# Moving a small subtraction from VectorE to GpSimd, and folding epsilon into the layer norm's statistics, in a two-layer graph attention kernel

**Profile.** The page is one execution under the profiler, slowest core; times in us unless marked ns, Lnnn a source line. Parts: engine busy times, 40 slices in busy tenths (PEclk is TensorE's granted clock), DMA queues, the critical chain, the costliest instruction groups (busy, mean ns, idle before and its releaser), DMA issues.

```text
span 158.5 us, 4087 instructions; the slowest of 8 cores (156.4 to 158.5 us)
## 1 busy us (share of the span) xinstructions
PE 134.8 (85%) x1252; PEld 123.2 (78%) x1252; DVE 111.2 (70%) x271; ACT 95.3 (60%) x284; POOL 86.8 (55%) x122
## 2 busy tenths in 40 slices
PE   5669999999999999999999998998899995966300
PEld 5569999989999799998889896987777874945100
DVE  0073577008775097069998899899999999979581
ACT  3456667866699716974579554866473857531430
POOL 2004103842488986985273499865865969352161
PEclk9999998889999999999999999999999999697855
DMA  4999999400000000000000000010001010100112
GB/s 128 232 315 244 335 309 308 141 0 6 0 0 0 6 0 0 6 0 0 0 4 2 0 6 0 4 50 0 4 4 50 4 52 0 52 4 0 48 50 100
DMA packets 4052, 9.77 MB, mean 62 GB/s; under 512 B 448, under 2 KB 1984, under 8 KB 4032
## 3 DMA queue, kind: packets, MB, share of 16 engines
q1 hardware_dynamic: 4032, 9.52, 19.4%
HBM read 7.95 MB, written 1.57 MB: 60 GB/s over the span
## 4 chain that ended last, share of the span: by engine, by line
PE 49%; DVE 18%; issue 11%; ACT 11%; POOL 4%; DMA 4%; DVEq 1%; POOLq 0%; SPq 0%; ACTq 0%
PE banks L472 33%; DVE weights L975 6%; ACT probs L692 6%; DMA x_in<-xt 4%; PE banks L537 3%; PE banks L524 3%; PE banks L514 3%; PE banks L615 2%; PE banks L620 2%; POOL prod L1142 1%; DVE mix L1019 1%; DVE neg_max L897 1%; DVE sum L1035 1%; DVE sum L918 1%; PE banks L598 1%
## 5 line engine op out<-in xcount | busy, mean ns | idle before, releaser
L975 DVE SCALAR_TENSOR_TENSOR weights<-banks,pqw,clip 128x128 f32<-128x128 f32 x96 | 26.2, 340 | 1.5 <-PE banks L598 1.5
L692 ACT ACTIVATE probs<-masked,neg_max 128x128 f32<-128x128 f32 x48 | 18.7, 393 | 8.3 <-DVE neg_max L897 8.2
L1128 POOL TENSOR_TENSOR probs<-probs,rden 128x768 f32<-128x768 f32 x8 | 11.8, 1470 | 18.6 <-DVE rden L904 18.0
L472 PE MATMUL banks<-xT,w_q 128*128 128x256 f32 x108 | 16.8, 307 | 2.9 <-DVE xT L376 2.9
L472 PEld LDWEIGHTS banks<-xT,w_q 128*128 128x128 f32 x108 | 15.7, 214 | 3.4 <-issue 3.4
L1142 POOL TENSOR_TENSOR prod<-th,const 128x768 f32<-128x768 f32 x8 | 15.0, 1879 | 3.0 <-ACT th L735 2.9
L472 PE MATMUL banks<-xT,w_k 128*128 128x256 f32 x108 | 16.4, 301 | 0.0
L472 PE MATMUL banks<-w_h,x1T 128*128 128x384 f32 x72 | 14.4, 344 | 1.0 <-DVE x1T L840 1.0
L472 PEld LDWEIGHTS banks<-xT,w_k 128*128 128x128 f32 x108 | 15.2, 208 | 0.0
L472 PE MATMUL banks<-w_g,x1T 128*128 128x384 f32 x72 | 15.1, 359 | 0.0
L472 PE MATMUL banks<-w_v,xT 128*128 128x384 f32 x72 | 14.7, 353 | 0.0
(11 more groups left out here) (110 smaller groups left out, 316.2 us busy)
## 6 DMA issues: line engine op xcount, KB each, us to landing
x_res<-xn SPq DMA_DIRECT2D x4, 384.0 KB, 9.1
y<-x_res SPq DMA_DIRECT2D x8, 192.0 KB, 1.9
weights<-wqk SPq DMA_DIRECT2D x3, 384.0 KB, 6.6
x_in<-xt SPq DMA_DIRECT2D x3, 384.0 KB, 8.0
w_stage<-wts SPq DMA_DIRECT2D x2, 576.0 KB, 9.7
weights<-wts SPq DMA_DIRECT2D x2, 576.0 KB, 6.2
const<-cst SPq DMA_DIRECT2D x1, 592.0 KB, 9.1
x_in<-xt SPq DMA_DIRECT2D x1, 387.0 KB, 5.6
```

The costliest lines, as they stand in the source:

```text
L472: last = te.matmul(dst, left(a, kt), right(b, kt), start=(kt + n == 0 and not begun), stop=(kt == KT - 1 and n == 2))
L692: last = act.activation(probs0[:, k % 2, b, j * P:(j + 1) * P], masked[:, k % 2, n, :], ACT.Exp, bias=neg_max[:, k % 2, n:n + 1], accum_ou ...
L975: last = dve.scalar_tensor_tensor(out=weights[:, g % 2, n, :], in0=src[:, i * P:(i + 1) * P], scalar=pqw[:, g % 2, 0, n:n + 1], in1=clip[: ...
L1128: pool.tensor_tensor(probs, probs, per_head(rden0[:], P), ALU.mult).then_inc(s_norm, 1)
```

**Old kernel.**

- time, median of 3 runs: 159.99 us (159.47 to 163.6)
- time of the profiled execution: 159.99 us
- its span on the slowest core (core 3): 158.5 us
- busy: TensorE matmul, VectorE, ScalarE, GpSimd: 134.8, 111.2, 95.3, 86.8 us
- busy of 20 us in each stretch 60-80, 80-100, 100-120, 120-140: TensorE: 19.87, 19.26, 18.39, 17.19 us
- the same: VectorE: 13.71, 18.46, 18.68, 18.47 us
- the same: GpSimd: 12.98, 13.76, 13.14, 14.54 us
- additions of epsilon (GpSimd, 16): 4.1 us
- low halves of q and w (VectorE, 8): 5.1 us

**Task.**

```python
def _layernorm(x, axis=-1, eps=1e-05):
    m = jnp.mean(x, axis=axis, keepdims=True)
    v = jnp.var(x, axis=axis, keepdims=True)
    return (x - m) / jnp.sqrt(v + eps)

# layer 0: 6 heads of 64, scores masked with adj
ctx = softmax(q @ k.T / sqrt(64) + bias) @ v
x = _layernorm(x + ctx @ Wf + bf)

# layer 1: 12 heads of 32
h = einsum('bnd,ade->bane', x, W)
th = tanh(h)
attn = th @ w_src + swap(th @ w_dst)
attn = where(attn >= 0, attn, 0.2 * attn)
attn = softmax(where(~adj, -999, attn))
f = elu(attn @ h + b)
gate = sigmoid(x @ H_w.T + H_b)
x = _layernorm(x + gate * f + (1 - gate) * x)
```

**Patch.** The step `qwlo` moves from VectorE's list to GpSimd's, as a plain `tensor_tensor` subtraction; the other steps keep their order. Each row of statistics grows from 6 to 9 numbers. The last three are written once at the start as a third triple (0, 0, D x eps), or D x eps/4 for the second norm; the aggregation over nine numbers then returns the variance with epsilon in it. The addition of epsilon on GpSimd, its semaphores and its tiles go.

```diff
+STATS = 9
 "DVE": (all eight ("qwlo", k) are taken out of the list)
 "POOL":
-        ("norm", 5), ("hb", 1), ("rows", 0), ("x_res", 3), ("rows", 1), ("prod", 2), ("rstd0", 3), ("norm", 6),
-        ("ex", 0), ("rstd0", 4), ("hb", 2), ("rows", 2), ("prod", 3), ("norm", 7), ("rstd0", 5), ("hb", 3),
-        ("rstd1", 0), ("prod", 4), ("ex", 1), ("rows", 3), ("hb", 4), ("rstd0", 6), ("prod", 5), ("ex", 2),
-        ("rows", 4), ("rstd1", 1), ("hb", 5), ("rows", 5), ("rstd0", 7), ("prod", 6), ("rstd1", 2), ("ex", 3),
-        ("hb", 6), ("prod", 7), ("rows", 6), ("ex", 4), ("rstd1", 3), ("rows", 7), ("hb", 7), ("ex", 5), ("rstd1", 4),
-        ("rstd1", 5), ("rstd1", 6), ("rstd1", 7),
+        ("norm", 5), ("qwlo", 0), ("hb", 1), ("rows", 0), ("qwlo", 1), ("x_res", 3), ("rows", 1), ("prod", 2),
+        ("rstd0", 3), ("norm", 6), ("ex", 0), ("rstd0", 4), ("qwlo", 2), ("hb", 2), ("rows", 2), ("prod", 3),
+        ("norm", 7), ("rstd0", 5), ("hb", 3), ("rstd1", 0), ("prod", 4), ("qwlo", 3), ("ex", 1), ("rows", 3),
+        ("hb", 4), ("rstd0", 6), ("prod", 5), ("qwlo", 4), ("ex", 2), ("rows", 4), ("rstd1", 1), ("qwlo", 5),
+        ("hb", 5), ("rows", 5), ("rstd0", 7), ("prod", 6), ("rstd1", 2), ("ex", 3), ("hb", 6), ("qwlo", 6),
+        ("prod", 7), ("rows", 6), ("ex", 4), ("qwlo", 7), ("rstd1", 3), ("rows", 7), ("hb", 7), ("ex", 5),
+        ("rstd1", 4), ("rstd1", 5), ("rstd1", 6), ("rstd1", 7),
...
-        stats0 = sb("stats0", [P, GRAPHS, 6])
+        stats0 = sb("stats0", [P, GRAPHS, STATS])
...
+            dve.memset(stats1[:, :, 6:8], 0.0)
+            dve.memset(stats1[:, :, 8], D * LN_EPS / 4).then_inc(s_eps, 1)
...
-                    dve.bn_stats(stats0[:, k, :], sum0[:, k % 2, :]).then_inc(s_st0, 1)
+                    dve.bn_stats(stats0[:, k, 0:6], sum0[:, k % 2, :]).then_inc(s_st0, 1)
                 elif name == "mv0":
...
                     dve.bn_aggr(mv0[:, k, :], stats0[:, k, :]).then_inc(s_mv0, 1)
...
-                    low(lo[:, :, :, 0:QUARTER], pqw[:, k % 2, 1:3, :].rearrange("p i (r t) -> p i r t", r=THIRDS),
-                        hi[:, :, :, 0:QUARTER]).then_inc(s_qwlo, 1)
...
+            pool.memset(stats0[:, :, 6:8], 0.0).then_inc(s_eps, 1)
+            pool.memset(stats0[:, :, 8], D * LN_EPS).then_inc(s_const, 1)
...
-                pool.tensor_tensor(ve, mv[:, 1:2], eps[:], ALU.add).then_inc(made_ve, 1)
-                if not_seen(made_ve, n):
-                    pool.wait_ge(made_ve, n)
-                pool.tensor_tensor(rstd, ve, minus_half[:], ALU.pow).then_inc(made_rstd, 1)
+                pool.tensor_tensor(rstd, mv[:, 1:2], minus_half[:], ALU.pow).then_inc(made_rstd, 1)
...
+                elif name == "qwlo":
+                    if not_seen(s_qwhi, 2 * k + 2):
+                        pool.wait_ge(s_qwhi, 2 * k + 2)
...
+                    pool.tensor_tensor(lo[:, :, :, 0:QUARTER], pqw[:, k % 2, 1:3, :].rearrange("p i (r t) -> p i r t", r=THIRDS),
+                        hi[:, :, :, 0:QUARTER].bitcast(F32), ALU.subtract).then_inc(s_qwlo, 1)
```

More of the change, by code:

```diff
@@ L116 @@
         ("mask", 4), ("mask", 5), ("max", 4), ("max", 5), ("sum0", 2), ("sd", 0), ("rden0", 4), ("vout", 4),
-        ("stats0", 2), ("mv0", 2), ("wlog", 0), ("rden0", 5), ("qwlo", 0), ("sd", 1), ("clo", 3), ("wlog", 1),
-        ("qwlo", 1), ("x1lo", 2), ("vout", 5), ("e", 0), ("e", 1), ("e", 2), ("sum0", 3), ("stats0", 3), ("clo", 4),
-        ("mask", 6), ("max", 6), ("mv0", 3), ("sd", 2), ("mask", 7), ("wlog", 2), ("rden1", 0), ("max", 7),
[6 rows of a table removed]
-        ("mv1", 1), ("mixa", 2), ("wlog", 5), ("mixb", 2), ("x1lo", 6), ("clo", 7), ("e", 12), ("qwlo", 5),
[3 rows of a table removed]
-        ("wlog", 7), ("mv1", 3), ("e", 18), ("mixa", 4), ("qwlo", 7), ("f_raw", 5), ("mixb", 4), ("e", 19),
[4 rows of a table removed]
[8 rows of a table added]
+        ("e", 11), ("vout", 7), ("sd", 5), ("mv1", 1), ("mixa", 2), ("wlog", 5), ("mixb", 2), ("x1lo", 6), ("clo", 7),
[8 rows of a table added]
     ],
@@ L214, in graph_layers @@
         sd_shift = sb("sd_shift", [P, 2, H1])
-        eps0 = sb("eps0", [P, 1])
-        eps1 = sb("eps1", [P, 1])
         minus_half = sb("minus_half", [P, 1])
@@ L247, in graph_layers @@
         sum0 = sb("sum0", [P, 2, D])
-        stats0 = sb("stats0", [P, GRAPHS, 6])
+        stats0 = sb("stats0", [P, GRAPHS, STATS])
         mv0 = sb("mv0", [P, GRAPHS, 2])
-        ve0 = sb("ve0", [P, GRAPHS])
         rstd0 = sb("rstd0", [P, GRAPHS])
@@ L280, in graph_layers @@
         sum1 = sb("sum1", [P, 2, D])
-        stats1 = sb("stats1", [P, GRAPHS, 6])
+        stats1 = sb("stats1", [P, GRAPHS, STATS])
         mv1 = sb("mv1", [P, GRAPHS, 2])
-        ve1 = sb("ve1", [P, GRAPHS])
         rstd1 = sb("rstd1", [P, GRAPHS])
@@ L300, in graph_layers @@
         s_scaled = sem("bias_q_scaled")
+        s_eps = sem("eps_terms_made")
         s_table = sem("table_loaded")
@@ L334, in graph_layers @@
         s_mv0 = sem("mv0_made")
-        s_ve0 = sem("var_eps0_made")
         s_rstd0 = sem("rstd0_made")
@@ L363, in graph_layers @@
         s_mv1 = sem("mv1_made")
-        s_ve1 = sem("var_eps1_made")
         s_rstd1 = sem("rstd1_made")
@@ L834, in _ @@
             dve.memset(one_hot[:].rearrange("p r e -> p (r e)")[:, 0:THIRDS * HD1:HD1 + 1], 1.0).then_inc(s_hot, 1)
-            dve.memset(eps1[:], LN_EPS / 4)
+            dve.memset(stats1[:, :, 6:8], 0.0)
+            dve.memset(stats1[:, :, 8], D * LN_EPS / 4).then_inc(s_eps, 1)
             dve.memset(minus_one[:], -1.0)
@@ L926, in step @@
                         dve.wait_ge(s_st0, k + 1)
+                    if not_seen(s_const, 4):
+                        dve.wait_ge(s_const, 4)
                     dve.bn_aggr(mv0[:, k, :], stats0[:, k, :]).then_inc(s_mv0, 1)
@@ L1039, in step @@
                         dve.wait_ge(s_sum1, k + 1)
-                    dve.bn_stats(stats1[:, k, :], sum1[:, k % 2, :]).then_inc(s_st1, 1)
+                    dve.bn_stats(stats1[:, k, 0:6], sum1[:, k % 2, :]).then_inc(s_st1, 1)
                 elif name == "mv1":
@@ L1043, in step @@
                         dve.wait_ge(s_st1, k + 1)
+                    if not_seen(s_eps, 2):
+                        dve.wait_ge(s_eps, 2)
                     dve.bn_aggr(mv1[:, k, :], stats1[:, k, :]).then_inc(s_mv1, 1)
@@ L1059, in _ @@
             pool.memset(ident[:], 0.0).then_inc(s_const, 1)
-            pool.memset(eps0[:], LN_EPS).then_inc(s_const, 1)
+            pool.memset(stats0[:, :, 6:8], 0.0).then_inc(s_eps, 1)
+            pool.memset(stats0[:, :, 8], D * LN_EPS).then_inc(s_const, 1)
             pool.memset(minus_half[:], -0.5).then_inc(s_const, 1)
@@ L1066, in _, with norm_terms @@
                                pattern=[[-1, P]], channel_multiplier=1).then_inc(s_const, 1)
-            def norm_terms(mv, ve, rstd, shift, eps, made_mv, made_ve, made_rstd, made_shift, n):
+            def norm_terms(mv, rstd, shift, made_mv, made_rstd, made_shift, n):
                 if not_seen(made_mv, n):
                     pool.wait_ge(made_mv, n)
-                pool.tensor_tensor(ve, mv[:, 1:2], eps[:], ALU.add).then_inc(made_ve, 1)
-                if not_seen(made_ve, n):
-                    pool.wait_ge(made_ve, n)
-                pool.tensor_tensor(rstd, ve, minus_half[:], ALU.pow).then_inc(made_rstd, 1)
+                pool.tensor_tensor(rstd, mv[:, 1:2], minus_half[:], ALU.pow).then_inc(made_rstd, 1)
                 if shift is not None:
@@ L1129, in step @@
                 elif name == "rstd0":
-                    norm_terms(mv0[:, k, :], ve0[:, k:k + 1], rstd0[:, k:k + 1], shift0[:, k:k + 1], eps0,
-                               s_mv0, s_ve0, s_rstd0, s_shift0, k + 1)
+                    norm_terms(mv0[:, k, :], rstd0[:, k:k + 1], shift0[:, k:k + 1], s_mv0, s_rstd0, s_shift0, k + 1)
                 elif name == "prod":
@@ L1153, in step @@
                     pool.tensor_tensor(by_head, by_head, over_heads(bias_1, H1), ALU.add).then_inc(s_h, 1)
+                elif name == "qwlo":
+                    if not_seen(s_qwhi, 2 * k + 2):
+                        pool.wait_ge(s_qwhi, 2 * k + 2)
+                    flat = qw_parts[:, k % 2].rearrange("p i c -> p (i c)")
+                    lo = flat[:, 2 * QUARTER:2 * QUARTER + 2 * QW_ROWS].rearrange("p (i r b) -> p i r b", i=2, r=THIRDS)
+                    hi = qw_parts[:, k % 2, :, 0:QW_ROWS].rearrange("p i (r b) -> p i r b", r=THIRDS)
+                    pool.tensor_tensor(lo[:, :, :, 0:QUARTER], pqw[:, k % 2, 1:3, :].rearrange("p i (r t) -> p i r t", r=THIRDS),
+                        hi[:, :, :, 0:QUARTER].bitcast(F32), ALU.subtract).then_inc(s_qwlo, 1)
                 elif name == "rows":
@@ L1177, in step @@
                 elif name == "rstd1":
-                    norm_terms(mv1[:, k, :], ve1[:, k:k + 1], rstd1[:, k:k + 1],
-                               None if k == LAST else shift1[:, k:k + 1], eps1, s_mv1, s_ve1, s_rstd1, s_shift1, k + 1)
```

(2 more changed lines are left out.)

**Effect.** The kernel now needs 0.56% more time.

| | before | after |
|---|---|---|
| time, median | 160.19 us | 161.12 us |
| ratio, 95% interval | | 1.0056 (1.0029 to 1.0084) |
| profiled execution: time, span | 159.99, 158.5 us | 160.87, 159.3 us |
| busy: TensorE matmul, VectorE, ScalarE, GpSimd | 134.8, 111.2, 95.3, 86.8 us | 134.1, 107.1, 95.1, 84.9 us |

The change makes the kernel a little slower, clear of the measurement's uncertainty, although VectorE gives up 4 us and GpSimd 2 us of busy time.

A forecast was written before the change was run, and what follows sets the result against it. TensorE alone bounds 64 to 80 us, VectorE, TensorE and ScalarE share to 140 us, GpSimd normalizations the end. 159.99 + 1.1 + 0.3 - 1.0 - 0.4 - 0.65 gave about 159.3, stated as 159.0 us; range 157.0 to 160.8 us.

The forecast's parts named there:

- The first low half will stop TensorE for about 1.1 us: First stretch, 64 to 80 us: queued behind GpSimd's multiplication of probs, ready near 69.9 us, stopping TensorE about 1.1 us.
- The other moves cost little; the fourth and the fifth come 0.3 us late: Halves four and five come behind prod on GpSimd, each about 0.3 us later than TensorE wants; 0.3 us in the sum.
- Relieving VectorE gives back 1.0 us: 80 to 140 us: eight subtractions, 5.1 us busy, leave VectorE; 0.5 to 1.5 us back, say 1.0.
- The shorter normalization gives 0.4 us in the middle and 0.65 us at the end: Each GpSimd normalization 0.33 to 0.48 us shorter: 0.4 us in the middle feeding x1, 0.65 us on the end chain.
- Stalls of TensorE are partly made up later: Over the whole kernel: later recovery of TensorE's stalls lowers the forecast from about 159.3 to 159.0 us.
- The slow case: Every low half queues behind a long GpSimd instruction, stopping TensorE 1 us for each of eight graphs, half counting: 163.4 us.

The follow-up runs named there:

- epsilon alone: The whole change with `qwlo` left on VectorE, so only epsilon as the third triple, against the kernel before: ratio 0.9988 (0.9956 to 1.002).

**Why the prediction was wrong.**

159.0 us was forecast, a gain of 1.0 us, in a range of 157.0 to 160.8 us. The kernel took 161.12 us against 160.19 us, 0.56% more (0.29% to 0.84%); two later measurements gave 0.53% and 0.75%.

**Main cause.** Two of the eight low halves now stand in GpSimd's list behind work that is not ready, and TensorE stops for them in stretches where nothing gives it slack: 1.10 us at the first, 0.99 us at the third. With only these two moved to GpSimd, and nothing else changed, the kernel took 2.9% longer, as much as with all eight moved alone (2.5%). With the whole change, but these two placed ahead of the multiplication of probs and of `exp_less_x` in GpSimd's list, both stops vanished and the kernel was 1.07 us faster than the whole change on the same chip (157.67 against 158.74 us), with no difference to the kernel before that could be told (ratio 1.0015, 0.998 to 1.0049; on another chip the same kernel had measured 1.0045, 1.0013 to 1.0078). What the rest of the change gives back, some 1.6 us on a core with a full clock, does not cover what the two stops cost, 2.3 us with all that follows from them.

Step by step:

- *The first low half will stop TensorE for about 1.1 us.* Right: 1.10 us.
- *The other moves cost little; the fourth and the fifth come 0.3 us late.* This is the step that failed. The fourth and fifth were sized well enough in sum, 0.3 us (TensorE waited 0.14 us for the fourth, which it had not done before, and 0.80 instead of 0.66 us for the fifth). The third was overlooked, and it cost 0.99 us. It could have been read from the trace of the kernel before. There VectorE wrote that half at 88.26 us, and TensorE took it at 90.78 us,

```profile
88.94 1.01 POOL L1176 TENSOR_TENSOR exp_less_x<-f_exp,x_res 128x384 f32<-128x384 f32 x1 [1.94 <-ACT f_exp L818]
90.01 0.19 POOL L1072 TENSOR_TENSOR ve<-mv,eps 128x1 f32<-128x1 f32 x1
90.35 0.68 POOL L1075 TENSOR_TENSOR rstd<-ve,minus_half 128x1 f32<-128x1 f32 x1
91.20 0.30 POOL L1079 TENSOR_SCALAR shift<-mv,rstd 128x1 f32<-128x1 f32 x1 [0.17 <-POOL rstd L1075]
```

  while GpSimd, in the place that the change gives it, is free only at 91.45 us. A slot behind these four rows cannot serve a matmul at 90.78 us.
- *Relieving VectorE gives back 1.0 us.* About 0.7 us: from the fourth transposition to the seventh, TensorE needed 24.83 us with the whole change and 25.54 us before (with epsilon alone 25.51 us). Of the 5.1 us that left VectorE, the longest piece, 2.85 us, was spent while TensorE had other work, as forecast.
- *The shorter normalization gives 0.4 us in the middle and 0.65 us at the end.* In the middle 0.5 us, from the first matmul with `w_f` to the first with `gate_rows` (26.91 to 26.41 us), and it came early, ahead of the stops. At the end 0.44 us: from the last reciprocal's start to the end of the last output, 7.28 us before and 6.84 us after. Epsilon alone was worth about 1.1 us on cores with a full clock, close to the 1.05 us of the forecast, but in the time it was 0.9988 (0.9956 to 1.002).
- *Stalls of TensorE are partly made up later* (0.3 us taken off). At full clock hardly: the two stops make the stretches that end with them 1.3 and 1.2 us longer than with the two halves earlier, and the next one 0.2 us shorter. In the time about half was, by a route that the forecast did not have: with the stops gone TensorE lost clock near the end on all eight profiled cores, and of 2.3 us only 1.07 us reached the time.
- *The slow case, in which all eight low halves stop TensorE for 1 us each and half of it counts, gives 163.4 us.* The sum is wrong: 159.99 us and 4.0 us, less the three gains of 2.05 us, make 161.9 us. Two of the eight did stop TensorE for about 1 us each, and on cores at full clock nearly all of it counted.

With the third stop at 1.0 us and the relief at 0.7 us, the sum of the terms stands at 160.6 us, 0.65 us more than before. That is what cores at full clock show: 0.6 us (118.2 against 117.6 us from the first `w_f` matmul to the end), and 0.7 us when the whole change was profiled once more (118.3 us). What is missing from there to the measured 0.9 us lies, as far as is known, in a term that the forecast did not have, TensorE's clock near the end. In one execution of the whole change three cores whose clock fell between 130 and 145 us ended 3.0 us later than those that kept it, and the slowest core sets the time. The fall comes without the change too, on six of eight cores in the first profiled execution of the kernel before. But with the change TensorE is granted less clock: on one chip and in the same rounds the granted clock, averaged over cores and executions, was 0.965 in the kernel before, 0.959 in the whole change and 0.953 with the two halves earlier, and in the profiled executions of the last two the loss lay behind 130 us. Why is open, and so is how much of the 0.9 us it makes; the 0.3 us is only what is left over.

**What to carry to other kernels.**

A small instruction moved to a less busy engine pays what stands ahead of it in that engine's list: not the engine's share of busy time but the end of its predecessor, waits included, has to be held against the start of the reader, once for each instance. Here four of eight were free, two made TensorE wait 0.14 us longer each, and two stopped it for 2.1 us; placed where GpSimd waited anyway, as soon as the input exists, those two stopped it no more. The Trainium skill advises elementwise work on a tile for VectorE and not for GpSimd (GPSIMD Engine Reference, section "4.1 Engine selection"), because of its rate. Here the rate made little of it: the 24 columns took 0.24 us on GpSimd and 0.17 us on VectorE, and the place in the list decided.

**What the runs showed of the hardware.**

A VectorE instruction of 24 columns that takes 0.17 us took 2.85 and 1.23 us in the kernel before, and ended each time within 0.05 us of the end of GpSimd's work beside it (73.46 against 73.42 us, 112.38 against 112.33 us). The six others took 0.17 to 0.18 us; beside five of them GpSimd had no instruction, beside one a short one of 0.30 us. The Trainium skill states that GpSimd shares its SBUF interfaces with VectorE, with contention for VectorE instructions that have two SBUF inputs (GPSIMD Engine Reference, section "8. Key points"); the subtraction has two, and by that rule the trace agrees. Not every stretched instruction ended with GpSimd's: two sums of 384 columns took 1.41 and 1.70 us instead of 0.55 us and ended 0.4 us behind the end of one GpSimd instruction, in the middle of the next.

The aggregation of statistics takes nine numbers nearly as fast as six: 189 ns against 174 to 175 ns, while the addition that it replaced took 255 ns on GpSimd and a wait behind it.

TensorE's granted clock in the last 25 us differs between cores of one execution. In one execution of the whole change five cores had 1.00 and three 0.66 to 0.73 between 130 and 135 us, and such a core ended some 3 us later; in the first profiled execution of the kernel before, it was 0.8 to 2.0 us. For a kernel on eight cores this makes differences of half a per cent hard to read from the time alone; the events of TensorE's list, up to the seventh transposition, repeated within 0.1 us between two executions of the whole change (90.70 and 90.74 us).
